# Two attention and mixture-of-experts layers on one core: routing logits in batches of four tiles, row norm on ScalarE, merged copies, and gathered output biases

## The diff under test

- The logits of four row tiles are made together: `gwt` is padded to 32 columns, and four matmuls write the transposed logits of the four tiles into four groups of 32 PSUM partitions (column groups of TensorE). ScalarE copies them to SBUF, TensorE transposes them back in one step, and ScalarE keeps them in `LG`, which the router reads in place of PSUM.
- `normalise` on ScalarE takes the place of `keep_row` on VectorE; GpSimd also forms its bias, minus mean times rstd.
- The transposes of the attention output and of a row tile now lie side by side in the bank, and one ScalarE copy (`keep_turned`) takes both.
- In layer 1 the argmax steps (`choose`, with `spread`, `count`, `build_values`) come later in VectorE's order.
- The two products in `R_ht` are made by VectorE and ScalarE in place of GpSimd.
- b2 is gathered by slot (`fetch_bias`) and added by VectorE in `keep_y`; the selection matrix, its per-slot copy and its matmul, and the splitting of b2 are gone.
- w1 is gathered in one indirect DMA for each slot, two neighbouring rows of w1 to a partition; the row transposes read every second column to match.

```diff
         PT = take(2 * JT * P).rearrange("p (f j q) -> p f j q", f=2, j=JT)
-        CR = take(2 * HK).rearrange("p (k n) -> p k n", k=KC)
-        XT = take(4 * D).rearrange("p (u k q) -> p u k q", u=2, k=KC)
+        cr_xt = take(2 * HK + 4 * D)
+        CR = cr_xt[:, 0:2 * HK].rearrange("p (k n) -> p k n", k=KC)
+        XT = cr_xt[:, 2 * HK:].rearrange("p (u k q) -> p u k q", u=2, k=KC)
+        TURNED = cr_xt[:, 0:8 * D].rearrange("p (u w k q) -> p u w k q", u=4, w=2, k=KC)
         OA = take(2 * D).rearrange("p (u d) -> p u d", u=2)
-        OT = take(D).rearrange("p (k q) -> p k q", k=KC)
-        RT = take(D).rearrange("p (k q) -> p k q", k=KC)
         SR = take(JT * P)
...
             finish(sp)
-        def tiles_of(pool, L):
-            r, n = R[L], NG // 2
-            pool.wait_ge(r["routed"], 2)
-            for part in range(2):
-                g = slice(part * n, (part + 1) * n)
-                nc.gpsimd.tensor_tensor(R_ht[:, g, 0], R_hi[:, g], R_g[:, g, None].to_broadcast([P, n, NS]), ALU.mult)
-                nc.gpsimd.tensor_scalar(R_ht[:, g, 1], R_hi[:, g], pcol, None, ALU.mult).then_inc(r["tiles_set"], 1)
-        def split_biases(pool, own):
-            pool.wait_ge(U["bias_loaded"], 64)
-            b, rest, high, mid = bst, b_rest, b_high, b_mid
...
-            own.done(nc.gpsimd.tensor_tensor(b2t[:], rest, mid, ALU.add))
-            pool.sem_inc(U["bias_split"], 1)
-            yield
         def pool_layer(pool, L, own):
             a, r, e = A[L], R[L], E[L]
-            def rstd(n, at, k):
+            def rstd(n, at, k, bias=False):
                 pool.wait_ge(a["stats"], n)
...
                 own.done(nc.gpsimd.tensor_scalar(VEPS[:, at:at + k], MV[:, at:at + k, 1], EPS, None, ALU.add))
-                nc.gpsimd.tensor_tensor(RSTD[:, at:at + k], VEPS[:, at:at + k], HALF[:, at:at + k],
-                                        ALU.pow).then_inc(a["rstd"], 1)
+                last = nc.gpsimd.tensor_tensor(RSTD[:, at:at + k], VEPS[:, at:at + k], HALF[:, at:at + k], ALU.pow)
+                if bias:
+                    own.done(last)
+                    last = nc.gpsimd.tensor_scalar(NBIAS[:, at:at + 1], MV[:, at, 0:1], RSTD[:, at:at + 1], -1.0,
+                                                   ALU.mult, ALU.mult)
+                last.then_inc(a["rstd"], 1)
             for p in range(NPAIR):
...
                                         ).then_inc(e[f"gathered_{i % 2}"], 16)
+            def fetch_bias(i):
+                if i >= 2:
+                    pool.wait_ge(e["y_read"], i - 1)
+                pool.indirect_dma_start(B2S[:, i % 2], None, b2,
+                                        bass.IndirectOffsetOnAxis(ap=texp[:, i:i + 1].bitcast(U32), axis=0)
+                                        ).then_inc(e[f"bias_here_{i % 2}"], 16)
             def add_rows(i):
...
                     pool.wait_ge(e["h_ready"], 2 * (i - WB) + 2)
-                for k in range(KC):
-                    pool.indirect_dma_start(W1S[:, i % WB, k], None, w1.rearrange("e r n -> (e r) n"),
-                                            bass.IndirectOffsetOnAxis(ap=w1row[:, i, k:k + 1], axis=0)
-                                            ).then_inc(e[f"w1_here_{i % WB}"], 16)
+                pool.indirect_dma_start(W1S[:, i % WB].rearrange("p k n -> p (k n)"), None,
+                                        w1.rearrange("e (r k) n -> (e r) (k n)", k=KC),
+                                        bass.IndirectOffsetOnAxis(ap=w1row[:, i:i + 1], axis=0)
+                                        ).then_inc(e[f"w1_here_{i % WB}"], 16)
             def fetch_routed(j):
...
                 fetch_share(i)
+                if i < 2:
+                    fetch_bias(i)
                 if i >= 4:
                     add_rows(i - 4)
+                    fetch_bias(i - 2)
             for i in range(NS - 4, NS):
                 add_rows(i)
+                if i + 2 < NS:
+                    fetch_bias(i + 2)
         @block.gpsimd
...
             pool_layer(pool, 1, own)
+        def route_bank(i):
+            return 4 + (3 * (i - 1) + 1) % 2
         def v_banks(L, b, f):
...
                                      ).then_inc(a["exp_done"], 1)
-            for i in range(NT + 4):
-                if i >= 4:
+            def keep_turned(i):
+                ws = ([0] if 2 <= i <= NT + 1 else []) + ([1] if i >= 4 else [])
+                if 0 in ws:
+                    act.wait_ge(a["o_t"], i - 1)
+                if 1 in ws:
                     act.wait_ge(a["row_t"], i - 3)
-                    nc.scalar.activation(RT, PS[:, 7, 0:D].rearrange("p (k q) -> p k q", k=KC),
-                                         ACT.Copy).then_inc(a["row_copied"], 1)
+                w0, w1 = ws[0], ws[-1] + 1
+                nc.scalar.activation(TURNED[:, i % 4, w0:w1],
+                                     PS[:, 7, w0 * D:w1 * D].rearrange("p (w k q) -> p w k q", w=w1 - w0, k=KC),
+                                     ACT.Copy).then_inc(a["turned_copied"], 1)
+            def normalise(t):
+                act.wait_ge(a["rstd"], NPAIR + t + 1)
+                reach(act, a["row_t"], t - 2)
+                reach(act, U[f"rows_stored_{t % 3}"], L * ROWS_L[t % 3] + (rows_of(t) - 16))
+                nc.scalar.activation(XNR[:, t % 3], Xt[:, t], ACT.Identity, bias=NBIAS[:, t % 4:t % 4 + 1],
+                                     scale=RSTD[:, t % 4:t % 4 + 1]).then_inc(a["ln2_done"], 1)
+            for i in range(NT + 6):
+                if i >= 8 and i % 4 == 0:
+                    act.wait_ge(U["lt_ready"], L * NBATCH + i // 4 - 1)
+                    nc.scalar.activation(LGT, PS[:, route_bank(i), 0:P], ACT.Copy).then_inc(U["lt_copied"], 1)
+                if i >= 8 and i % 4 == 1:
+                    t = 4 * (i // 4 - 2)
+                    act.wait_ge(U["lg_ready"], L * NBATCH + i // 4 - 1)
+                    nc.scalar.activation(LG[:, t:t + 4, 0:NW[L]],
+                                         PS[:, route_bank(i), 0:P].rearrange("p (g e) -> p g e", g=4)[:, :, 0:NW[L]],
+                                         ACT.Copy).then_inc(U["lg_set"], 1)
                 if 1 <= i <= NT:
...
                     keep_p(i - 1, 1)
-                if 2 <= i <= NT + 1:
-                    act.wait_ge(a["o_t"], i - 1)
-                    nc.scalar.activation(OT, PS[:, 7, 0:D].rearrange("p (k q) -> p k q", k=KC),
-                                         ACT.Copy).then_inc(a["o_t_copied"], 1)
-                if 1 <= i <= NT:
                     keep_p(i - 1, 2)
+                if 2 <= i <= NT + 3:
+                    keep_turned(i)
+                if 3 <= i <= NT + 2:
+                    normalise(i - 3)
                 if i < NT:
...
                 nc.scalar.activation(wgt[:, 2], wgt[:, 2], ACT.Exp, scale=-1.0).then_inc(r["exp_out"], 1)
+            act.wait_ge(r["routed"], 2)
+            nc.scalar.activation(R_ht[:, :, 1], R_hi, ACT.Copy, scale=pcol).then_inc(r["tiles_set"], 1)
         def act_experts0(act):
...
                     build_values(p // 4)
-                if L and p >= 3 and p % 2:
-                    choose((p - 3) // 2)
-                if L and p == 5:
-                    spread(0)
-                if L and p == 7:
-                    count(0)
-                    build_values(0)
+                if L and p == 4:
+                    choose(0)
             if L:
+                choose(1)
+                spread(0)
+                choose(2)
+                count(0)
+                build_values(0)
                 choose(3)
...
             a, r = A[L], R[L]
-            dve.wait_ge(a["row_used"], NT)
-            lw = PS[:, 7, D:D + NT * NW[L]].rearrange("p (t e) -> p t e", t=NT)
+            dve.wait_ge(U["lg_set"], (L + 1) * NBATCH)
+            lw = LG
             lg = lw[:, :, 0:NE]
...
                                     HIGH[:, :, None].to_broadcast([P, NG, NS]), ALU.is_equal).then_inc(r["routed"], 1)
+            dve.wait_ge(r["routed"], 2)
+            nc.vector.tensor_tensor(R_ht[:, :, 0], R_hi, R_g[:, :, None].to_broadcast([P, NG, NS]),
+                                    ALU.mult).then_inc(r["tiles_set"], 1)
             if L == 0:
...
                 row = R_c[:, 208:208 + NS]
-                own.done(nc.vector.tensor_scalar(row, tex, float(D), pcol, ALU.mult, ALU.add))
-                for k in range(KC):
-                    nc.vector.tensor_scalar(w1row[:, :, k], row, float(k * P), None, ALU.add).then_inc(r["w1_rows"], 1)
-                nc.vector.tensor_scalar(selc[:], tex[0:3 * NE], rmod, None, ALU.is_equal
+                own.done(nc.vector.tensor_scalar(row, tex, float(P), pcol, ALU.mult, ALU.add))
+                nc.vector.tensor_copy(w1row[:], row).then_inc(r["w1_rows"], 1)
+                nc.vector.tensor_scalar(selc[:], tex[0:NE], pcol[0:NE], None, ALU.is_equal
                                         ).then_inc(r["w1_rows"], 1)
...
```

(113 more changed lines are left out.)

33 lines of the change are left out of this document (4 added, 29 removed).

## The computation

```
x: (2, 1024, 256)   ctx: (2, 77, 256)   16 heads of 16   8 experts, top 2
x = x + tanh(g_xattn[0]) * attention0(layernorm(x), ctx) # (softmax(q k^T * scale) v) @ W_proj + b_proj
x = x + tanh(g_ffn[0])   * moe0(layernorm(x))            # F = 1024, biases b1 and b2
x = x + tanh(g_xattn[1]) * attention1(layernorm(x), ctx) # memory slots chosen by argmax(q ctx^T)
x = x + tanh(g_ffn[1])   * moe1(layernorm(x))            # I = 352, plus a shared expert

moe0: gates = softmax(x @ gate_w); s, e = top_k(gates, 2); s = s / sum(s)
      y_e = gelu(x @ w1[e] + b1[e]) @ w2[e] + b2[e];  out = sum_k s_k * y_{e_k}
attention1: idx = argmax(q @ ctx^T); mem = ctx[idx]; K, V = split(mem @ Wkv^T); softmax(q K^T * scale) V @ Wc^T
moe1: gates as above; y_e = (silu(x @ wg[e]) * (x @ wu[e])) @ wd[e];  out = sum_k s_k * y_{e_k}
      + sigmoid(x @ shared_gate) * shared expert
```

## Where the time went without the edit

| what | value |
| --- | --- |
| time, median of 3 runs | 937.37 us (936.07 to 937.54) |
| the profiled execution's own time | 938.75 us |
| its span | 936.9 us |
| TensorE (PE) busy | 839.9 us, 90% |
| VectorE (DVE) busy | 397.4 us, 42% |
| ScalarE (ACT) busy | 286.0 us, 31% |
| GpSimd (POOL) busy | 402.1 us, 43% |
| chain that ended last | PE 86%, DVE 7%, DMA 2%, issue 2% |
| mean granted TensorE clock | 0.943 of full speed |

### One profiled run, no edit

One profiled execution on the slowest core, in us unless ns is written; L12 is line 12 of the kernel. 1 busy time (PEld: TensorE's weight loads), 2 busy tenths in 40 slices (PEclk: granted clock), 3 DMA queues, 4 the chain that ended last, 5 costly groups with the idle time before them and its releaser, 6 DMA issues.

```text
span 936.9 us, 16317 instructions
## 1 busy us (share of the span) xinstructions
PE 839.9 (90%) x5534; PEld 705.2 (75%) x5535; DVE 397.4 (42%) x1186; ACT 286.0 (31%) x742; POOL 402.1 (43%) x461
## 2 busy tenths in 40 slices
PE   4889997279999999999997669999668999999998
PEld 4778886168888888888885668888546777777766
DVE  4568885800110000000003367887583434443465
ACT  2345552023333333333331214555211212121211
POOL 3412211467777777677732100011025676676100
PEclk9989998579999999999998879999879999999999
DMA  7800202076666666666635900100001222212262
GB/s 233 276 1 24 69 24 68 3 234 173 180 175 174 170 174 172 170 170 171 169 68 185 333 2 7 35 30 24 23 2 36 61 68 61 64 62 71 79 195 84
DMA packets 63937, 101.18 MB, mean 108 GB/s; under 512 B 9380, under 2 KB 49887, under 8 KB 63879
## 3 DMA queue, kind: packets, MB, share of 16 engines
q0 software_dynamic: 24960, 61.40, 24.2%
q1 hardware_dynamic: 38151, 38.81, 12.9%
q10 hardware_dynamic: 768, 0.20, 0.1%
HBM read 81.74 MB, written 18.64 MB: 107 GB/s over the span
## 4 chain that ended last, share of the span: by engine, by line
PE 86%; DVE 7%; DMA 2%; issue 2%; POOL 1%; ACT 1%; ACTq 0%; DVEq 0%; SPq 0%; POOLq 0%
PE PS L1437 16%; PE PS L1446 14%; PE PS L1510 13%; PE PS L1529 8%; PE PS L1315 7%; PE PS L1299 5%; PE PS L1334 3%; PE PS L1229 3%; PE PS L1278 3%; PE PS L1520 2%; PE PS L1351 2%; PE PS L1206 2%; PE PS L1501 1%; PE PS L1427 1%; PE PS L1343 1%
## 5 line engine op out<-in xcount | busy, mean ns | idle before, releaser
L1437 PE MATMUL PS<-arena,W 128*128 128x128 f32 x1248 | 151.6, 280 | 2.1 <-ACT arena L685 2.1
L1510 PE MATMUL PS<-W 128*128 (+1 forms) x440 | 151.6, 468 | 0.9 <-ACT W L711 0.9
L1437 PEld LDWEIGHTS PS<-arena,W 128*128 128x128 f32 x1248 | 144.2, 194 | 7.2 <-ACT arena L685 2.8
L697 ACT ACTIVATE arena<-PS,arena 128x128 f32<-128x128 f32 x312 | 89.1, 369 | 191.2 <-PE PS L1437 191.2
L1446 PE MATMUL PS<-W,arena 128*128 x624 | 141.2, 379 | 0.8 <-DVE arena L1083 0.8
L1083 DVE TENSOR_SCALAR arena<-PS,share 128x256 f32<-128x256 f32 x39 | 18.9, 484 | 266.6 <-PE PS L1449 266.6
L1446 PEld LDWEIGHTS PS<-W,arena 128*128 128x128 f32 x624 | 115.5, 190 | 15.1 <-issue 1.0
L447 POOL TENSOR_SCALAR small<-small 128x1 f32<-128x1 f32 (+1 forms) x48 | 10.6, 220 | 265.0 <-DVE small L912 205.5
L1510 PEld LDWEIGHTS PS<-W 128*128 128x128 f32 x440 | 80.5, 193 | 29.3 <-issue 1.8
L471 POOL DMA_INDIRECT share<-shares,row_of x78 | 74.0, 949 | 23.8 <-issue 23.8
L498 POOL DMA_INDIRECT W<-in_L_ffn_w_dram,w1row x78 | 73.7, 945 | 23.6 <-issue 19.7
(11 more groups left out here) (223 smaller groups left out, 1133.2 us busy)
## 6 DMA issues: line engine op xcount, KB each, us to landing
W<-in_L_ffn_w_dram SPq DMA_DIRECT2D x8, 1024.0 KB, 12.0
rows<-XN SPq DMA_DIRECT2D x32, 128.0 KB, 1.7
arena<-parts SPq DMA_DIRECT2D x16, 256.0 KB, 3.9
W<-in_L_ffn_w_gate_dram SPq DMA_DIRECT2D x8, 352.0 KB, 8.0
W<-in_L_ffn_w_up_dram SPq DMA_DIRECT2D x8, 352.0 KB, 8.2
X<-in_x_dram SPq DMA_DIRECT2D x4, 512.0 KB, 10.5
sums<-X SPq DMA_DIRECT2D x2, 1024.0 KB, 5.1
X<-sums SPq DMA_DIRECT2D x4, 512.0 KB, 5.4
```

Of the source, the lines that this page charges most:

```text
L697: last = nc.scalar.activation(FB["HT"][:, u, 4 * s + c], PS[:, 2 * u + s, c * P:(c + 1) * P], ACT.Gelu, bias=BC[:, u, 4 * s + c:4 * s + c ...
L1437: last = nc.tensor.matmul(PS[:, 2 * u + s, c * P:(c + 1) * P], W1S[:, q, k, (4 * s + c) * P:(4 * s + c + 1) * P], FB["XT"][:, u, k], start ...
L1510: last = nc.tensor.matmul(PS[:, 2 * u + s, 0:F1], FS["XT"][:, u, k], W1a[:, bass.ds(ex * WG1 + (s * KC + k) * F1, F1)], start=k == 0, stop ...
```

## Timing with the edit

Change in run time: -3.8%.

The kernel takes 902.2 us after the change (median of 4 runs, 900.41 to 902.41), against 937.45 us before in the same comparison: a ratio of 0.9615, 95% interval 0.9587 to 0.9643. The profiled execution has a span of 900.1 us, where that of before had 936.9 us. The prediction was 915 us with a range of 906 to 926 us, so the kernel is faster than the whole range.

A forecast was written before the change was run, and what follows sets the result against it. The prediction took TensorE to bound nearly every stage touched; its terms, 10 - 3 + 8 - 0.5 + 8 = 22.5 us saved, gave about 915 us, between 906 and 926 us.

The forecast's parts named there:

- the price of the b2 matmul: Experts of layer 0: the bias matmul between down and next up product goes, 0.21 us times 39 slots, 8 us saved.
- The queries of layer 1: Argmax order in layer 1: later order takes away VectorE's 21.0 us of waits for TensorE's scores; 8 us gain expected.
- a deduction that wasn't there: Queries of layer 1: 14 us of argmax work move behind the last norm, leaving 8 us expected beside 21.0 us of waits.
- The router of layer 0: GpSimd products leave the router, but VectorE's work is nearly as long: 1 us gained in layer 0, 1 us lost in layer 1.
- The attention tiles: Attention of both layers: four column groups side by side, batch about 0.7 us, 0.37 us saved on some 28 tiles, about 10 us.
- The open ends of the attention: Each layer's attention end: batch, two copies, transpose and extra GpSimd step stand in the open; 1.6 us lost per layer, 3 us.
- The strongest rival: Experts of layer 0: bias gather holds up w1 transfers 0.8 us per slot, 31 us, about 946 us; chance of slower 0.04.

## Looking back

### Why the prediction was wrong: three terms too small, all in the same direction

The kernel went from 937.45 to 902.2 us, 35.3 us, where 22.5 us were forecast. Three parts of the change make nearly all of it: the missing b2 matmul, worth 16 us alone, the later argmax steps, worth 12.8 us alone, and the shorter attention tiles, 10.0 us in the two profiles, of which the ends of the attention take back 4.8 us. The spans of the two profiles differ by 36.8 us, 14.3 us more than forecast; 6.9 us of that lie in the experts of layer 0, 5.6 us in the queries of layer 1 and 1.8 us in the router of layer 0.

**The main cause of the miss: the price of the b2 matmul.** The prediction took the matmul that adds b2 at 0.21 us per slot of layer 0, the gap between the down product and the next up product, and so 8 us for 39 slots. The slot fell from 7.65 to 7.26 us, and the experts of layer 0 from 302.8 to 288.0 us. With nothing but that matmul left out, the slot was 7.245 us and the kernel 16 us faster (ratio 0.9830, 0.9794 to 0.9866). The missing part stood in the same rows: the matmul itself started 0.311 us after its predecessor where its neighbours follow at 0.216 us, and the up product's second instruction came 0.213 us after the first where the others come at 0.112 us. The gap of 0.21 us held only one of three late starts, each about 0.1 us. They belong to weights that fill 24 rows among weights that fill 128: with zero rows added up to 128 the same bfloat16 matmul cost 0.11 us and no late start, a slot of 7.357 us, and with 24 rows in float32 the late starts stayed, a slot of 8.067 us. The gather of b2 and VectorE's addition that took the matmul's place cost nothing per slot: the 7.26 us are the 7.245 us without the matmul and 0.016 us for row transposes that read every second column.

The weight loads show where the late starts arise: between weights of 128 rows the next load begins 0.21 us ahead of its matmul, while the load of the 24-row weights began only with its matmul, after 0.33 us of idle time. The Trainium skill, TensorEngine Tiling (Array Packing), section Tiling Modes, states that changing the tiling mode "drains the TensorE". That weights of 24 rows among weights of 128 are such a change no run here shows. If they are, the trace agrees: in float32, where the narrow matmul is two instructions, the loads stood idle for 0.33 us ahead of the first narrow one and ahead of the first full one, and not between the two narrow ones.

**The queries of layer 1: right mechanism, a deduction that wasn't there.** The prediction took VectorE's 21.0 us of waits for the scores as the cause, and then kept only 8 us of them because 14 us of argmax work would move behind the last norm. The stage fell from 62.2 to 48.7 us, 13.6 us; with the order of the argmax steps alone changed it fell to 48.5 us and the kernel by 12.8 us (ratio 0.9864, 0.9841 to 0.9887). The deduction was the failed step. It covered up a second one, that all of the waits would go. From the last norm to the end of the last argmax VectorE took 16.0 us before and 15.8 us after, since the old order had a wait of 7.24 us and two of the four argmax steps there already. Nearly all of the gain, 13.2 us, lies ahead of the end of the last norm, and of the 21.0 us of waits 7.1 us stayed, so 13.9 us went.

On TensorE's side two things went. It had stood idle twice, for 5.7 and 5.9 us, for norms that VectorE made only after an argmax step; after the change its longest pause between the tiles there is 2.5 us. And part of what VectorE waited for was TensorE at the half clock, 1.2 GHz of 2.4: the pairs of tiles behind the two pauses took 5.93 and 5.38 us where a pair at the full clock takes 3.03 us. The pauses are 9.0 us of the gain and the slow pairs 5.3 us, against 0.7 us lost elsewhere in the stage. The Trainium skill, TensorE: Matmul & The Clock Gate, Part 1, has the clock fall to 4/8 after idleness; the trace agrees, with a granted clock of 0.57 over 526 to 534 us before, and 1.00 over 504.5 to 521 us after.

**The router of layer 0: VectorE's own work was shorter than assumed.** The prediction held that VectorE's own work was nearly as long as GpSimd's four products and gave 1 us for moving them. It was 2.8 us, from 32.8 to 30.0 us. With the products alone moved, the bias lookup started 21.0 us after the router's first maximum where it had started at 23.8 us, so the products had held that path up by 2.8 us; the stretch fell only to 31.2 us, since the first slot also needs its rows. Their gather waits for VectorE's row numbers: it began 26.2 us after the first maximum before, 24.4 us with the products moved and 24.1 us in the kernel after. Those 2.1 us belong to the change. The other 0.7 us or so lie between the start of that gather and the row transposes, 5.5 us before and 4.7 us after; in kernels that leave this part as it was the same piece took 4.6 to 5.7 us, so it is not told from scatter. The merging of the two w1 gathers has no part that can be shown: alone, it left the row gather at 26.2 us.

**The attention tiles: the total as forecast, the saving per tile smaller.** It expected 0.37 us saved per tile, some 10 us in all. The two layers together gave 10.0 us. A plain tile went from 6.23 to 5.76 us in layer 0 and from 6.41 to 5.94 us in layer 1, a tile with a batch in it took 6.33 and 6.51 us, and one with the transpose back 5.86 and 6.05 us. That is 0.31 and 0.30 us per tile over a group of four. The batch with its transpose back cost 0.7 us, as forecast. But leaving out the logits gave back only 0.47 us and not the 0.54 us that they fill in the chain, mostly since the transposes behind them took 1.02 us where they had taken 0.93 us: as with b2, the time that an instruction fills was not what leaving it out gave back. That the total still came out was in part luck. The last tile of each layer was 0.45 us shorter, and the first, which has no logits in either kernel, 0.3 and 0.2 us. The 16 instructions of a batch took 0.57 us, 0.036 us apiece, where transposes of the same width start 0.11 us apart, so the four column groups did run side by side. ScalarE's larger copy and its normalisation hid behind the attend matmuls.

**The open ends of the attention: 4.8 us in place of 3.** The prediction took off 1.6 us for each layer's end. Layer 0 lost 1.5 us and layer 1 3.3 us, and the clock had a hand in both. The last projection took 2.09 us before and 1.56 us after in layer 0, 1.15 us before and 2.09 us after in layer 1, as the granted clock fell earlier or later. Without it the ends lost 2.0 and 2.4 us, so the term was too small in both layers, and its agreement in layer 0 was luck.

**The strongest rival did not occur.** It was that the gather of b2, 128 reads of one row, would hold up the w1 transfers by 0.8 us a slot. The traffic did rise: over the experts of layer 0 the DMA engines were busy 62% of the time before and 72% after, at 163 and 190 GB/s. But every slot after the second took 7.26 to 7.27 us, so TensorE waited for neither w1 nor b2 there.

**What is left open.** The kernel after reaches its first attend 1.6 us earlier. Three loads of b2 are gone from the start, but no run isolates them, and kernels that leave the start as it was reached their first attend after 57.2 to 58.4 us, where the kernel before took 58.2 us and the kernel after 56.6 us.

### What to carry to other kernels

Price a matmul that differs in shape from its neighbours by the period of the loop with and without it, or by the starts of the two instructions before and behind it, not by the gap that it fills: here 0.11 us of work cost 0.41 us, and zero rows up to 128 would have taken back 0.30 us of it without moving the work at all. When a pause leaves TensorE idle, add to it what TensorE then does at the half clock, which was 2.9 us and 2.4 us for the two pauses here. A step that waits for a result just asked for belongs behind independent work in an engine's order: one change of order gave 12.8 us with the same instructions. Before a gain is put down to an instruction that is gone from an engine's order, look at what the next one waits for: the row gather waited for VectorE's row numbers and started at the same time with one w1 gather ahead of it as with two.

### What the runs showed of the hardware

- A matmul with weights of 24 rows between matmuls with weights of 128 rows made three starts late by 0.10 us each: its own, that of the matmul behind it, and that of the one after. In float32, where it is two instructions, there were four. With 128 rows there were none. The load of the 24-row weights began with its matmul, after 0.33 us of idle time, and that of 128-row weights 0.21 us ahead of its matmul. Only 24 and 128 rows were measured.
- A batch of 16 matmuls into four column groups took 0.57 us, 0.036 us apiece, where transposes of the same width start 0.11 us apart.
- Row transposes that read every second float32 column cost 0.24 us for two in place of 0.22 us, 0.016 us per slot.
- The length of a half-clock stretch can differ between kernels that are the same up to that point. From 54 to 70 us, in the attention of layer 0, the granted clock was 0.89 in the profile of the kernel before and 0.58 in that of the kernel with the new argmax order, though the two do the same there; the last tile's attend started 91.6 and 95.1 us after the first. That is 3.5 us which belong to no change. The profile with the shorter stretch had taken 938.75 us, well inside the 933 to 941 us over which the kernel before spread in all comparisons, so how much of that spread comes from this stretch is open.
